# Metaformer block on eight cores: biases loaded in 128 copies, an early exponent on ScalarE, pair 3 normalised on GpSimd, and reordered low parts

## The edit

Output and gate biases are no longer a part of the biases' row. They come from memory in 128 copies, straight into b_og, by a load of their own between the token loads of pairs 2 and 3; their spreading matmul and the copy out of its bank are gone, and those who waited for them wait for the load. ScalarE begins with an exponent of one column, whose result is not used. The normalisation of pair 3 goes from ScalarE to GpSimd, and the low part of expert piece 4 from VectorE to GpSimd. GpSimd's root of pair 2 stands ahead of the first residual sum. On ScalarE the experts' biases are copied in step 0 and not in the first stage, and the high part of piece 3 stands ahead of the second query exponent. On VectorE the residual of tile 0 stands ahead of mixing's low part. On TensorE both tiles of pair 3's keys are projected ahead of the query weights' means.

```diff
--- before.py
+++ after.py
@@ -33,14 +33,14 @@
 EXPERT_BANKS = 3
 WARM_UP = 9
 FLAT = 2
-B_COLS = 3 * C + E + 1
+B_COLS = 2 * C
 B_ROW = P - 1
 GATE_OPS = 8
 LAST = (0, 1, 2, "biases", 3, 4, 5, 6, 7)
 
 GROUPS = [slice(0, GC + 2 * C)] + [slice(GC + 2 * g * C, GC + 2 * (g + 1) * C) for g in (1, 2, 3)]
 PIECES = [(0, 0), (1, 0), (0, 1), (1, 1), (0, 2), (1, 2), (0, 3), (1, 3)]
-DVE_PIECES = (0, 2, 4)
+DVE_PIECES = (0, 2)
 
 
 def need(engine, semaphore, count):
@@ -64,7 +64,7 @@
     return slice(AHEAD + at.start, AHEAD + at.stop)
 
 
-def build(nc, x_cm, x_tm, wk, wq, wv, wv_last, wo, b_rows, w_gated, b_exp, out):
+def build(nc, x_cm, x_tm, wk, wq, wv, wv_last, wo, b_rows, b_wide, w_gated, b_exp, out):
     ctx = ExitStack()
     with ctx:
         def sb(name, shape, dt=F32):
@@ -107,6 +107,7 @@
         be_top = sb("be_top", [STACK, C], F32R)
         be = sb("be", [STACK, C], F32R)
         bo_mean = sb("bo_mean", [P, 1])
+        first_exp = sb("first_exp", [P, 1])
 
         x_in = sb("x_in", [P, PAIRS, K2, 2 * P])
         x_tok = sb("x_tok", [P, TILES, C])
@@ -176,7 +177,7 @@
         xk_banks = (banks[6], banks[5])
         p_kv = banks[7]
         p_tn, p_g = banks[6], banks[7]
-        p_bkq, p_bog = banks[6], banks[7]
+        p_bkq = banks[6]
         p_ksum = banks[4][:, 0:C]
         p_sixth = banks[6][:, 0:C]
         p_den = banks[6][:, 0:4 * HEADS]
@@ -195,13 +196,14 @@
 
         ld_w = [sem("ld_wk"), sem("ld_wq")]
         ld_wv, ld_wo, ld_b, ld_be = (sem(n) for n in ("ld_wv", "ld_wo", "ld_b", "ld_be"))
+        ld_og = sem("ld_og")
         ld_wv_last, wv_set = sem("ld_wv_last"), sem("wv_set")
         ld_e = [sem(f"ld_e{g}") for g in range(len(GROUPS))]
         cm_loaded = [sem(f"cm_loaded{p}") for p in range(PAIRS)]
         tm_loaded = [sem(f"tm_loaded{p}") for p in range(PAIRS)]
         y_stored = sem("y_stored")
         const_set, ones_set, pad_set = sem("const_set"), sem("ones_set"), sem("pad_set")
-        varied_set = sem("varied_set")
+        varied_set, n1_gp = sem("varied_set"), sem("n1_gp")
         w_pair_set, w_mean_done, w_set_in = sem("w_pair_set"), sem("w_mean_done"), sem("w_set_in")
         wo_mean, wo_set, bo_mean_set = sem("wo_mean"), sem("wo_set"), sem("bo_mean_set")
         bias_spread, bias_set = sem("bias_spread"), sem("bias_set")
@@ -267,6 +269,7 @@
             load_tokens(1)
             load_projection(1, wq)
             load_tokens(2)
+            sp.dma_start(b_og[:, :], b_wide).then_inc(ld_og, 16)
             load_tokens(3)
             sp.dma_start(be_raw[:, :], b_exp).then_inc(ld_be, 16)
             sp.dma_start(wv_t[:, :, :], wv).then_inc(ld_wv, 16)
@@ -319,6 +322,12 @@
                     gp.tensor_scalar(shift1[:, t:t + 1], stats1[:, t, 0:1], rstd1[:, t:t + 1], -1.0,
                                      ALU.mult, ALU.mult).then_inc(shift1_set, 1)
 
+            def normalise(p):
+                gp.wait_ge(shift1_set, 2 * p + 2)
+                for t in (2 * p, 2 * p + 1):
+                    gp.tensor_scalar(n1[:, t, 0:C - 1], x_tok[:, t, 0:C - 1], rstd1[:, t:t + 1], shift1[:, t:t + 1],
+                                     ALU.mult, ALU.add).then_inc(n1_gp, 1)
+
             def value_weights():
                 gp.wait_ge(ld_wv, 16)
                 gp.wait_ge(ld_wv_last, 16)
@@ -327,7 +336,7 @@
 
             def add_bias(p):
                 if p == 0:
-                    gp.wait_ge(bias_set, 2)
+                    gp.wait_ge(ld_og, 16)
                 gp.wait_ge(tm_loaded[p], 16)
                 gp.tensor_tensor(x_res[:, pair(p)], x_tok[:, pair(p)], b_o.unsqueeze(1).to_broadcast([P, 2, C]),
                                  ALU.add).then_inc(x_res_set, 1)
@@ -416,13 +425,15 @@
 
             scale_input(0)
             scale_input(1)
+            scale_input(2)
             add_bias(0)
-            scale_input(2)
             scale_input(3)
+            normalise(3)
             add_bias(1)
             value_weights()
             experts_low(1)
             experts_low(3)
+            experts_low(4)
             dot_queries(1)
             experts_low(5)
             experts_low(6)
@@ -437,14 +448,11 @@
         @block.scalar
         def _(act):
             act.dma_start(b_pad[B_ROW:B_ROW + 1, :], b_rows).then_inc(ld_b, 16)
+            act.activation(first_exp[:, :], nc.const_aps.tensor(1.0, [P, 1], F32), ACT.Exp)
 
             def projection_biases():
                 act.wait_ge(bias_spread, 1)
                 act.activation(b_kq1[:, :], p_bkq[:, :], ACT.Identity, bias=1.0).then_inc(bias_set, 1)
-
-            def other_biases():
-                act.wait_ge(bias_spread, 2)
-                act.activation(b_og[:, :], p_bog[:, 0:C + E + 1], ACT.Copy).then_inc(bias_set, 1)
 
             def output_weight_means():
                 act.wait_ge(ld_wo, 16)
@@ -459,7 +467,7 @@
                     act.activation(wo_c[:, k, 0:C], wo_raw[:, k], ACT.Identity, bias=wo_c[:, k, C:C + 1]).then_inc(wo_set, 1)
 
             def output_bias():
-                act.wait_ge(bias_set, 2)
+                act.wait_ge(ld_og, 16)
                 act.activation(bo_copy[:, :], b_o, ACT.Copy, scale=1.0 / C, accum_out=bo_mean[:, :]).then_inc(bo_mean_set, 1)
 
             def biases_high():
@@ -575,6 +583,8 @@
                     queries_out(s // 2 + 1)
                 if s < TILES - 1:
                     scale_pair(s)
+                if s == 0:
+                    biases_high()
                 if s > 0:
                     bias_out(s - 1)
                 if s == TILES - 2:
@@ -588,21 +598,18 @@
             projection_biases()
             normalise(0)
             keys_exp(0)
-            other_biases()
             normalise(1)
             output_bias()
             keys_exp(1)
-            biases_high()
             normalise(2)
             keys_exp(2)
-            normalise(3)
             keys_exp(3)
             queries_exp(0)
             experts_high(0)
             experts_high(1)
             experts_high(2)
+            experts_high(3)
             queries_exp(1)
-            experts_high(3)
             experts_high(4)
             output_weight_means()
             products_out()
@@ -762,7 +769,7 @@
             def gate_logits(t):
                 i = t % 2
                 if t == 0:
-                    dve.wait_ge(bias_set, 2)
+                    dve.wait_ge(ld_og, 16)
                 dve.wait_ge(gated, t + 1)
                 dve.wait_ge(rstd2_step, 2 * t + 2)
                 dve.scalar_tensor_tensor(logit[:, i], p_g[:, 0:E + 1], rstd2[:, t % 4:t % 4 + 1], b_g,
@@ -897,7 +904,6 @@
             experts_low(0)
             queries_map(1)
             experts_low(2)
-            experts_low(4)
             dot_queries(0)
             mask_kv()
             denominator_sums(0)
@@ -906,8 +912,8 @@
             denominator_sums(1)
             queries_in(2)
             invert_denominators(1)
+            residual(0)
             mix_low()
-            residual(0)
             tokens_low(0)
             residual(1)
             queries_in(3)
@@ -939,11 +945,11 @@
                 for _ in range(n - FLAT):
                     pe.matmul(p_kv[:, 0:P], f32(varied[:, :]), f32(varied[:, :]), start=True, stop=True)
 
-            def spread_biases(to, at):
+            def spread_biases():
                 pe.wait_ge(ones_set, 2)
                 pe.wait_ge(pad_set, 1)
                 pe.wait_ge(ld_b, 16)
-                pe.matmul(to[:, 0:at.stop - at.start], ones[0:B_ROW + 1, :], b_pad[:, at], start=True, stop=True).then_inc(bias_spread, 1)
+                pe.matmul(p_bkq[:, :], ones[0:B_ROW + 1, :], b_pad[:, :], start=True, stop=True).then_inc(bias_spread, 1)
 
             def weight_means(n):
                 pe.wait_ge(ones_set, 1)
@@ -977,7 +983,10 @@
             def add_keys(p):
                 if p == 0:
                     pe.wait_ge(const_set, ROW_CONSTS)
-                pe.wait_ge(n1_set, 2 * p + 2)
+                if p == PAIRS - 1:
+                    pe.wait_ge(n1_gp, 2)
+                else:
+                    pe.wait_ge(n1_set, 2 * p + 2)
                 pe.wait_ge(k_set, p + 1)
                 for c in (1, 0):
                     for t in (2 * p, 2 * p + 1):
@@ -1158,13 +1167,11 @@
             project_first_keys(0)
             weight_means(0)
             project_first_keys(1)
-            spread_biases(p_bkq, slice(0, 2 * C))
+            spread_biases()
             project_keys(1)
-            spread_biases(p_bog, slice(2 * C, B_COLS))
             project_keys(2)
-            project_keys(3, 1)
+            project_keys(3)
             weight_means(1)
-            project_keys(3, 1, 1)
             add_keys(0)
             project_queries(0)
             project_queries(1)
@@ -1207,7 +1214,8 @@
     x_tm = x.transpose(0, 2, 1).reshape(CORES, PAIRS, 2, P, C).transpose(0, 1, 3, 2, 4).reshape(CORES, PAIRS, P, 2 * C)
     x_cm, x_tm = _np.ascontiguousarray(x_cm), _np.ascontiguousarray(x_tm)
 
```

(4 more changed lines are left out.)

## The computation

```python
def block(x, wq, bq, wk, bk, wv, bv, wo, bo, W_gate, b_gate, W_thr, b_thr, W_exp, b_exp):
    # x: (8, 256, 32, 32). _ln_c is a layer norm over channels, _ln_t one over the token's 256 columns
    x = x + attention(_ln_c(x))
    t = tokens(x)                                # (8, 1024, 256)
    t = t + ffn(_ln_t(t))
    return image(t)

def attention(x):                                # 8 heads of 32, L = 1024
    Q = elu(conv1x1(x, wq, bq)) + 1
    K = elu(conv1x1(x, wk, bk)) + 1
    V = conv1x1(x, wv, bv) / L
    KV = einsum("bhld,bhlv->bhdv", K, V)
    Z = 1 / (einsum("bhld,bhd->bhl", Q, K.sum(-2)) + 1e-6)
    out = einsum("bhld,bhdv,bhl->bhlv", Q, KV, Z) * L
    return conv1x1(out, wo, bo)

def ffn(x):                                      # 8 experts of 256 x 256
    gates = softmax(x @ W_gate + b_gate)
    adapted = gates - sigmoid(x @ W_thr + b_thr) * 0.25
    weights = adapted * (adapted >= 0)
    weights = weights / where(sum(weights) == 0, 1, sum(weights))
    return einsum("etf,te->tf", x @ W_exp + b_exp, weights)
```

## The kernel as it stood

| what | value |
| --- | --- |
| time, median of 3 runs | 94.66 us (94.42 to 95.32) |
| profiled execution: its own time, its span | 94.02 us, 92.2 us (cores 91.4 to 92.2 us) |
| TensorE matmul (PE) busy | 87.6 us, 95% |
| TensorE weight load (PEld) busy | 75.6 us, 82% |
| VectorE (DVE) busy | 70.9 us, 77% |
| GpSimd (POOL) busy | 59.0 us, 64% |
| ScalarE (ACT) busy | 45.1 us, 49% |
| granted TensorE clock, mean by core | 0.994 to 1.0 of full speed |
| chain that ended last | PE 76%, ACT 8%, DVE 6%, POOL 4%, issue 2% |

### Its profile

One profiled execution on the slowest core, in us unless ns is written; L12 is line 12 of the kernel. 1 busy time (PEld: TensorE's weight loads), 2 busy tenths in 40 slices (PEclk: granted clock), 3 DMA queues, 4 the chain that ended last, 5 costly groups with the idle time before them and its releaser, 6 DMA issues.

```text
span 92.2 us, 1718 instructions; the slowest of 8 cores (91.4 to 92.2 us)
## 1 busy us (share of the span) xinstructions
PE 87.6 (95%) x474; PEld 75.6 (82%) x474; DVE 70.9 (77%) x230; ACT 45.1 (49%) x133; POOL 59.0 (64%) x122
## 2 busy tenths in 40 slices
PE   6999999999979999999999999999999999999960
PEld 6977878888768778898888889889889789788850
DVE  1107399999998869989798889785886775888880
ACT  0002975999977866540745172265184264372200
POOL 6701529896827989730569999699928638649600
PEclk9999999999999999999999999999999999999998
DMA  2979999993000000000000100101000101001011
GB/s 31 294 165 305 313 282 241 296 329 125 0 4 14 0 0 0 0 0 7 0 0 0 57 0 0 57 4 64 0 0 16 41 0 56 0 0 64 0 60 57
DMA packets 4235, 6.64 MB, mean 72 GB/s; under 512 B 417, under 2 KB 1665, under 8 KB 4226
## 3 DMA queue, kind: packets, MB, share of 16 engines
q1 hardware_dynamic: 4224, 6.53, 23.8%
q10 hardware_dynamic: 2, 0.00, 0.0%
HBM read 5.49 MB, written 1.05 MB: 71 GB/s over the span
## 4 chain that ended last, share of the span: by engine, by line
PE 76%; ACT 8%; DVE 6%; POOL 4%; issue 2%; DVEq 0%; POOLq 0%
PE bank L925 61%; PE bank L940 3%; ACT we_hi L473 3%; ACT n L484 2%; DVE acc_last L858 2%; PE bank L1048 2%; PE bank L1021 2%; POOL rstd L316 2%; POOL x_res L332 1%; PE bank L937 1%; ACT k_e L491 1%; POOL shift L319 1%; PE bank L1115 1%; PE bank L997 1%; DVE bank L677 1%
## 5 line engine op out<-in xcount | busy, mean ns | idle before, releaser
L925 PE MATMUL bank<-we_hi,n_hi 128*128 128x512 f32 (+2 forms) x82 | 22.7, 358 | 0.0
L925 PE MATMUL bank<-we_hi,n_lo 128*128 128x512 f32 (+2 forms) x82 | 21.7, 346 | 0.0
L925 PE MATMUL bank<-we_lo,n_hi 128*128 128x512 f32 (+2 forms) x82 | 21.7, 345 | 0.0
L925 PEld LDWEIGHTS bank<-we_hi,n_lo 128*128 128x128 f32 x82 | 14.1, 188 | 2.2 <-DVE n_lo L759 0.2
L925 PEld LDWEIGHTS bank<-we_lo,n_hi 128*128 128x128 f32 x82 | 14.2, 188 | 2.0
L806 DVE SCALAR_TENSOR_TENSOR acc<-bank,w_scale,acc 128x256 f32<-128x256 f32 x28 | 13.5, 481 | 0.8 <-PE bank L925 0.3
L925 PEld LDWEIGHTS bank<-we_hi,n_hi 128*128 128x128 f32 x82 | 13.2, 189 | 1.0
L526 ACT ACTIVATE square<-x 128x256 f32<-128x256 f32 x8 | 3.3, 418 | 12.8 <-DVE x L743 12.8
L388 POOL TENSOR_TENSOR triple<-bias_sum,x_in 128x256 f32<-128x256 f32 x7 | 5.2, 738 | 5.2 <-ACT x_in L564 5.1
L338 POOL TENSOR_TENSOR we_lo<-we_raw,we_hi 128x512 fp32r<-128x512 f32 (+1 forms) x5 | 7.2, 1438 | 1.3 <-ACT we_hi L473 1.2
L531 ACT ACTIVATE n_hi<-bank 128x256 fp32r<-128x256 f32 x8 | 3.1, 384 | 9.6 <-PE bank L1048 9.4
(11 more groups left out here) (137 smaller groups left out, 201.2 us busy)
## 6 DMA issues: line engine op xcount, KB each, us to landing
we_raw<-in_w_gated SPq DMA_DIRECT2D x3, 512.0 KB, 11.7
x_in<-in_x_cm SPq DMA_DIRECT2D x4, 256.0 KB, 6.3
x_tok<-in_x_tm SPq DMA_DIRECT2D x4, 256.0 KB, 7.2
out_x<-y SPq DMA_DIRECT2D x8, 128.0 KB, 1.9
we_raw<-in_w_gated SPq DMA_DIRECT2D x1, 522.0 KB, 9.2
wkq_t<-in_wk SPq DMA_DIRECT2D x1, 256.0 KB, 2.7
wkq_t<-in_wq SPq DMA_DIRECT2D x1, 256.0 KB, 7.7
wv_t<-in_wv SPq DMA_DIRECT2D x1, 256.0 KB, 7.7
```

The lines of the kernel that those rows point to most:

```text
L925: m = pe.matmul(to, a, b, start=first and n == 0, stop=last and n == len(terms) - 1)
```

## Forecast, written ahead of the run

The prediction took TensorE to bound the kernel nearly everywhere, by its queue and its gaps ahead of 26.17 us. It summed 0.45 + 0.69 + 0.02 = 1.16 us, from 94.66 to 93.5 us, range 92.9 to 94.2.

## Timing with the edit

Change in run time: -1.2%.

The changed kernel takes 93.64 us in the median of 6 runs, the kernel before 94.67 us in 6 runs beside it. The ratio is 0.9883 with a 95% interval of 0.9841 to 0.9924, so some 1.1 us are won. (One of the six runs after, at 103.94 us, had two cores at a granted clock of 0.838 and is left out of the ratio.)

A forecast was written before the change was run, and what follows sets the result against it.

The forecast's parts named there:

- a matmul less in TensorE's queue: TensorE, from 10.34 us: the spreading of output and gate biases goes and all behind it shifts forward, 0.45 us won.
- idle time ahead of the key sums: TensorE ahead of line 990's matmul: the wait for ScalarE's late xk copy goes whole as ScalarE has less work, 0.69 us.
- VectorE's new order: VectorE's residual ahead of mixing's low part: guards a place with some 0.05 us of wait; 0 to 0.05, summed as 0.02.
- TensorE's queue was without gaps from 4.81 to 25.48 us: TensorE ahead of the key sums: no gaps in its queue, so the 0.45 us taken out shifts all behind it.
- The forecast's fallback: If ScalarE stays late with its xk copy, only the matmul's 0.45 us is won: 94.2 us.
- nothing in what is added should bind: GpSimd's normalisations (some 1.5 us) and expert piece (about 1.3) meet idle times, 2.27 us ahead of q_dot; the load delays late-used loads.
- The forecast's way to a slower end: GpSimd late with q_dot or pair 3's tokens opens a TensorE gap over 1.5 us: 95.1 us; slower by over 1% 0.04.
- The added load of biases: New load of output and gate biases: under half of a 256 KB one, delays only loads that are used late.

## Afterwards

### Why the time came out as forecast, and two of its steps did not hold

The forecast was 93.5 us and the time 93.64. The sum was 0.45 us for a matmul less in TensorE's queue, 0.69 us for idle time ahead of the key sums, closed by the work taken off ScalarE, and 0.02 us for VectorE's new order. The total holds; the ground given for the first two terms doesn't, and that their sum of 1.14 us comes out beside a shown 1.12 us is in part luck: a first term that is worth nothing on its own, a second that is too small in size and not wholly won, and a loss from a reordering that was not counted.

**Main cause.** The main cause of the gain is the early exponent, by which ScalarE's table load of 1.28 us runs at 1.22 us, when the engine is idle, and no longer between the statistics of pair 0 and the key centres. Alone on the kernel before it won 0.7 us (ratio 0.9922, 0.9891 to 0.9954); the change without it won 0.5 us (0.9951, 0.9900 to 1.0002), with it 1.1 us (0.9883). The load stood at the head of a chain that set when ScalarE's copy of the summed key products (xk), and with it TensorE's key sums, could start: key centres, centring of the keys on VectorE, statistics, root on GpSimd, normalisations and exponents on ScalarE. From the first key projection with centred weights (k_w) to the key sums TensorE took 17.45 us in the median of the cores before and 16.40 after. The Trainium skill, "ScalarE: Activation LUTs", section "What ACT_TABLE_LOAD costs", gives 1283 ns for such a load and another 1380 ns for a drain at each switch of set. The trace agrees with the first figure (1.28 us) and shows no drain behind the one load here, the program's first and not a switch between two sets in use: with the load in its old place the key centres started at 9.97 us, where the load that began at 8.68 ended.

**That TensorE's queue was without gaps from 4.81 to 25.48 us, so that 0.45 us less work shifts all behind it: wrong.** With the output and gate biases loaded in 128 copies and their spreading matmul gone, and nothing else changed, the stretch from the first k_w matmul to the key sums on cores that didn't wait for x_in was 17.3 to 17.6 us, as before, and on all cores the xk copy still began 15.8 us after the key centres. The chain described above ran past TensorE, and what was taken out of its queue came back as a wait ahead of the query weights' means, for their operand w_pair from VectorE: 0.16 to 0.50 us on the four cores that didn't wait for x_in, which the timeline puts down to "issue". A trace of it was to be seen in the kernel before: the twelve k_w matmuls from 10.79 us take 12 x 0.215 = 2.6 us (eight matmuls of this shape take 1.73 us in the same stage), and the means came only at 13.59. The forecast's fallback, that 0.45 us is won even if ScalarE stays late, was therefore wrong too. The times of that run, a ratio of 0.9962 (0.9923 to 1.0002), don't decide it; the stretches do. In company with the early exponent the matmul is worth its length: put back into the changed kernel it lengthened the stretch by 0.4 us, to 16.8. There the key centres are out of the way (with the early exponent alone the stretch is 16.57 to 16.67 us, however early they are), and what holds up the means on TensorE holds up the xk copy.

**That the gap of 0.69 us ahead of the key sums goes whole, as ScalarE has less work: right in kind, wrong in cause and size.** The gap fell to 0.19 us. The two normalisations on GpSimd were to buy the slack, but alone they bought nothing (ratio 1.0032, 0.9995 to 1.0069): ScalarE ran without idle time from 17.86 us to the xk copy, but VectorE's maps stood just ahead of it, and 0.38 and 0.32 us of new waits took the freed time. The step that was missed in the change is on TensorE: the query weights' means moved behind the second tile of pair 3's keys, 0.86 us later (from 4.40 to 5.26 us after the first k_w matmul), and by way of the centred query weights (q_w) on VectorE and the exponents on ScalarE that came back at the xk copy. With the means in their old place the gap was gone, and the stretch fell by another 0.35 us, to 16.05. That is more than the 0.19 us shown as idle, because a block of matmuls shows as busy until its modelled end: from the start of the last 24 key products to the key sums it is 5.56 us in the changed kernel, and 5.18 on six of the eight cores with the means in their old place, where nothing is waited for, so 0.38 us were lost. By the same count the gap before was 26.17 - 20.14 - 5.18 = 0.85 us.

**0 to 0.05 us for VectorE's residual ahead of mixing's low part: too small, if the order is the cause.** From the key sums' matmul to the end 0.17 us were won (63.72 to 63.55). The two matmuls that turn the first tokens show it, in the chain of waits of the kernel before and of the changed one:

```profile
33.49 0.36 PE bank L1048 x2
```

```profile
32.81 0.22 PE bank L1057 x2
```

By the timeline of core 5 they start 0.95 us after the query projections ahead of them before, 0.86 after; and the next matmuls follow 0.28 us later before, 0.22 after: 0.15 us in all. On the cores of the four kernels with VectorE's old order the first distance is 0.94 to 1.01 us, on those of the four with the new 0.86 or 0.87. The order was not run alone, so that it is the cause is not shown: the four kernels with it hold most of the other changes too.

**The sum, put right,** on the slowest core of each profile (17.55 us before, 16.43 after): matmul gone 0.45; wait ahead of the means gone 0.21, with 0.08 more in the means themselves, against 0.09 slower key projections; lateness of the key sums 0.85 down to 0.38, so 0.47. That is 1.12, and with 0.15 from VectorE's order 1.27 us. It needs the early exponent for 0.67 of its first 1.12: without it 0.45 of them was left (17.10 us).

**That nothing in what is added should bind: right for the normalisations, and just missed for GpSimd's query product.** GpSimd's two normalisations took 1.12 us (1.5 forecast), and were done at 20.3 us, some 3 us before TensorE came to them (the last eight key products begin near 23.3). But the idle time of 2.27 us ahead of its query product (q_dot) was used up whole, as its three low parts of the weights took 4.72 us, 1.57 each where 1.3 was put. On seven cores q_dot still began within 0.1 us of its input; on core 1 it came 0.27 us after it, VectorE's qz beside it took 0.82 us in place of 0.69, and TensorE lost 0.08 us. The forecast's way to a slower end, a late q_dot, is there in small. It costs more where the key sums come early or GpSimd late: in the kernel with the query weights' means in their old place and in the one without the early exponent the time from the key sums to the end was 63.65 and 63.69 us in the median, against 63.55, with q_dot 0.3 us behind its input on most cores. The added load of biases, 132.5 KB, is just over half of a 256 KB one and not under it; nothing hangs on that.

**What stays open.** The first k_w matmul came at 8.78 us in the median of the cores in the profile after, 8.28 before. On three cores of the changed kernel it stands behind a wait of 0.64 to 1.18 us for x_in, and on another TensorE waited 1.58 us for x_in at its first projection. The kernels with the early exponent show 8.48, 8.50, 8.69 and 8.78 us, those without 8.28, 8.29, 8.44 and 8.45. That may be an effect of the early table load or of chance; in one profile of each kernel the cores differ by 0.8 to 1.4 us among themselves, so the runs here don't settle it.

### What to carry to other kernels

An engine that is busy without a gap isn't thereby what sets the time: follow the chain of waits back past the busy stretch, since work taken out of a queue that another chain overtakes is given back as a wait further on, 0.45 us of it whole in this kernel. Look for the one-off cost that stands behind the first data, such as a table load, and run it while the engine is idle; here an exponent of one column won 0.7 us alone, where 1.09 us of work moved to another engine won nothing. When a queue is reordered, price what each moved operation feeds: a reorder that costs its own engine nothing took 0.35 us by way of two others. And an idle time ahead of an operation is slack only up to its length: GpSimd's 2.27 us were filled to the brim, and on some cores its next product came late.

### What the runs showed of the hardware

- A table load of ScalarE takes 1.28 us at the start of the program and ahead of the key centres alike, but only there does it delay anything: on core 5 the key centres start 1.35 us after the first k_w matmul with the load ahead of them, and 0.08 us after it with the load done while the engine was idle.
- GpSimd normalises 128 x 255 elements with a scale and a shift by partition in about 0.56 us (1.12 us for two), less than its 0.73 us for a sum of two tensors of 128 x 256; ScalarE takes 1.09 us for the same two.
- VectorE seems to be slowed while GpSimd works: VectorE's product of 128 x 512 elements (qz) took 0.69 us on every core where it overlapped with GpSimd's q_dot by up to 0.12 us, and 0.82 to 0.89 us where by 0.26 us or more; two of VectorE's low parts of the weights took 1.76 us in the kernel before and 2.69 us with two of GpSimd's beside them. No run changes that overlap alone.
- A wait of TensorE that directly follows its own matmuls is shown shorter than it is: 0.21 us of idle time stood for 0.38 us lost.
